# Fold of the attention weights: bias rows formed by vector sums, GpSimd's weight splits moved, second stage prepared at other points

**Trace summary.** The page is one execution under the profiler, slowest core; times in us unless marked ns, Lnnn a source line. Parts: engine busy times, 40 slices in busy tenths (PEclk is TensorE's granted clock), DMA queues, the critical chain, the costliest instruction groups (busy, mean ns, idle before and its releaser), DMA issues.

```text
span 648.3 us, 11295 instructions
## 1 busy us (share of the span) xinstructions
PE 639.7 (99%) x4023; PEld 559.0 (86%) x4023; DVE 454.5 (70%) x1271; ACT 239.4 (37%) x515; POOL 132.8 (20%) x263
## 2 busy tenths in 40 slices
PE   8999999999999999999999999999999999999998
PEld 4787888879787899999999998888889889889888
DVE  5977676767747376876876866777776767767553
ACT  5423233332324343434444444343332332333321
POOL 1213040332102323432332322211010110100100
DMA  7480011000000000000000000000000000000001
GB/s 248 135 261 1 2 51 48 2 1 0 1 0 1 1 1 1 2 2 1 1 2 1 2 2 1 1 2 1 8 27 33 1 32 32 0 32 0 33 1 66
DMA packets 17020, 16.73 MB, mean 26 GB/s; under 512 B 1744, under 2 KB 16464, under 8 KB 16976
## 3 DMA queue, kind: packets, MB, share of 16 engines
q1 hardware_dynamic: 15600, 14.33, 6.7%
q10 hardware_dynamic: 1376, 1.84, 0.8%
HBM read 11.96 MB, written 4.19 MB: 25 GB/s over the span
## 4 chain that ended last, share of the span: by engine, by line
PE 90%; DVE 5%; ACT 1%; DMA 1%; issue 1%; ACTq 0%; DVEq 0%
PE s L320 38%; PE q L768 20%; PE q L1517 8%; PE s L1490 7%; PE s L1438 3%; PE q L1438 3%; PE q L1504 3%; PE q L291 2%; DMA moe_raw_gu<-in_w_up 1%; PE q L300 1%; PE q L333 1%; DVE moe_gu L608 1%; DVE moe_hid L614 1%; DVE moe_h_lo L619 1%; PE s L1016 1%
## 5 line engine op out<-in xcount | busy, mean ns | idle before, releaser
L320 PE MATMUL s<-xt_hi,gu_hi 128*128 128x512 f32 x384 | 123.5, 402 | 0.0
L517 ACT ACTIVATE moe_h_hi<-moe_hid 128x512 fp32r<-128x512 f32 x96 | 60.7, 632 | 167.1 <-DVE moe_hid L614 166.7
L320 PE MATMUL s<-xt_lo,gu_hi 128*128 128x512 f32 x384 | 120.9, 395 | 0.1
L320 PE MATMUL s<-xt_hi,gu_lo 128*128 128x512 f32 x384 | 120.6, 395 | 0.0
L608 DVE TENSOR_TENSOR moe_gu<-moe_sg,s 128x512 f32<-128x512 f32 x96 | 65.7, 685 | 72.2 <-PE s L320 40.0
L768 PE MATMUL q<-dn_hi,moe_h_hi 128*128 128x256 f32 x384 | 109.5, 285 | 1.5 <-DVE moe_h_lo L619 1.2
L768 PE MATMUL q<-dn_hi,moe_h_lo 128*128 128x256 f32 x384 | 106.9, 278 | 0.0
L768 PE MATMUL q<-dn_lo,moe_h_hi 128*128 128x256 f32 x384 | 106.9, 278 | 0.0
L320 PEld LDWEIGHTS s<-xt_lo,gu_hi 128*128 128x128 f32 x384 | 72.0, 187 | 17.7 <-DVE xt_lo L248 0.4
L320 PEld LDWEIGHTS s<-xt_hi,gu_lo 128*128 128x128 f32 x384 | 72.0, 187 | 17.5
L320 PEld LDWEIGHTS s<-xt_hi,gu_hi 128*128 128x128 f32 x384 | 68.7, 188 | 15.2 <-issue 0.5
(11 more groups left out here) (228 smaller groups left out, 1064.6 us busy)
## 6 DMA issues: line engine op xcount, KB each, us to landing
x<-in_x SPq DMA_DIRECT2D x7, 512.0 KB, 3.5
out<-x SPq DMA_DIRECT2D x7, 512.0 KB, 2.9
moe_raw_gu<-in_wq SPq DMA_DIRECT2D x3, 512.0 KB, 7.7
moe_raw_gu<-in_proj SPq DMA_DIRECT2D x3, 512.0 KB, 4.7
wq_proj<-in_w_down SPq DMA_DIRECT2D x1, 768.0 KB, 10.8
moe_raw_gu<-in_w_gate ACTq DMA_DIRECT2D x1, 640.0 KB, 7.1
moe_raw_gu<-in_w_up ACTq DMA_DIRECT2D x1, 640.0 KB, 8.9
wk<-in_wk SPq DMA_DIRECT2D x1, 512.0 KB, 4.0
```

Source lines behind the costliest of these rows:

```text
L320: last = self.nc.tensor.matmul(out, self.w[a][:, k, block_of], b[:, par, k, :], start=i == 0, stop=i == len(terms) - 1)
L517: nc.scalar.activation(h_hi[:, par, fb, :], hid[:, fb % 2, :], ACT.Copy).then_inc(hi_done, 1)
```

**Timings so far.**

- median of 3 runs: 650.43 us (649.83 to 650.83)
- profiled execution, its own time: 650.07 us
- its span in the trace: 648.3 us
- TensorE (PE) busy: 639.7 us (99%)
- VectorE (DVE) busy: 454.5 us (70%)
- ScalarE (ACT) busy: 239.4 us (37%)
- GpSimd (POOL) busy: 132.8 us (20%)
- PE on the chain that ended last: 90% of the span
- VectorE on that chain: 5%

**Task.**

```python
# x: (4, 1024, 256) float32; D = 256, 8 experts of 96 features, top 2; 16 heads in 4 groups of 128
def moe_forward(x, w_gate_router, w_gate_proj, w_up_proj, w_down_proj):
    scores = jnp.einsum('bsd,ed->bse', x, w_gate_router)
    topk_scores, topk_idx = jax.lax.top_k(scores, TOP_K)
    topk_probs = jax.nn.softmax(topk_scores, axis=-1)
    weights = jnp.sum(topk_probs[..., None] * jax.nn.one_hot(topk_idx, E, dtype=x.dtype), axis=-2)
    gate = jnp.einsum('bsd,efd->bsef', x, w_gate_proj)
    up = jnp.einsum('bsd,efd->bsef', x, w_up_proj)
    hidden = jax.nn.silu(gate) * up
    return jnp.einsum('bsef,edf,bse->bsd', hidden, w_down_proj, weights)

def attention(x, WQ, bQ, WK, bK, WV, bV, proj):
    Q = x @ WQ.T + bQ                                       # 16 heads side by side, 2048 wide
    K = jnp.tile((x @ WK.T + bK).reshape(b, t, NG, HS), (1, 1, R, 1)).reshape(b, t, NH * HS)
    V = jnp.tile((x @ WV.T + bV).reshape(b, t, NG, HS), (1, 1, R, 1)).reshape(b, t, NH * HS)
    scores = jnp.where(causal[None], -jnp.inf, jnp.einsum('btd,bsd->bts', Q, K))
    attn = jax.nn.softmax(scores, axis=-1) / jnp.sqrt(jnp.float32(HS))
    return jnp.einsum('bts,bsd->btd', attn, V) @ proj

x = x + 0.5 * moe(layernorm(x))
x = x + attention(layernorm(x))
x = x + 0.5 * moe(layernorm(x))
```

**Patch.** The two bias rows are no longer products with a broadcast bias column. VectorE now forms, on each of the 128 partitions, the sum over the 4 groups of a bias value times a weight row: four dependent operations of 258 elements for bQ and WK, four of 256 for bV and proj, and four of 8 for bV and the routed proj. This is done in the last chunk of the first stage, the first two ahead of `gate_up(c, 2)`, together with the statistics of the attention's first four tiles. The rows are split once (ScalarE in `rows_high`, ahead of the last `silu`; VectorE in `rows_low`, behind the last chunk's last `low`), and TensorE multiplies a matrix of ones with each part: 2 products a row in place of 12. The first of these stands at the head of the fold, behind a wait for `rows_lo_done`. The normalisation moves to behind `weigh(c, 2)`, and GpSimd splits wk, wq, wv and the routed proj after it. In the attention the last step's scores stand earlier on TensorE, the first gate product of the next stage right behind the transposes of the step before, and VectorE prepares that stage after the step's maximum.

```diff
@@ -375,7 +375,7 @@
             raw_dn = fold.aw["raw_dn"]
             fold.parts_in((h_hi, h_lo), (xt_hi, xt_lo))
             raw_rt = sb("raw_rt", [P, KD, E])
-            fold.router_in(raw_rt, (xt_hi, xt_lo), sb)
+            fold.router_in(raw_rt, raw_gu, (xt_hi, xt_lo), sb)
             x_in = prep.x_in
             gate_in = [sem("gate0_in"), sem("gates_in")]
             up_in = [sem("up0_in"), sem("ups_in")]
@@ -485,9 +485,11 @@
                         nc.gpsimd.memset(as_f32(fold.ones), 1.0).then_inc(fold.ones_set, 1)
             prep.token_weights(pool, CHUNKS - 1, wb_made)
             if load is not None:
-                for n in ("proj", "bv", "bq", "wk", "wq", "wv", "proj_r"):
+                fold.part_low(pool, "proj")
+                after.rstd_of(pool, 0)
+                pool.wait_ge(after.xn_done, 1)
+                for n in ("wk", "wq", "wv", "proj_r"):
                     fold.part_low(pool, n)
-                after.rstd_of(pool, 0)
 
         @block.scalar
         def _(act):
@@ -524,6 +526,8 @@
                 hi(c, par, 0)
                 if first:
                     prep.xt_high(act, c + 1, 1 - par, 1, misc_ps)
+                if last and fold is not None:
+                    fold.part_high(act, "proj", [(folded, 2 * (R - 1))])
                 hi(c, par, 1)
                 if not last and not first:
                     prep.xt_high(act, c + 1, 1 - par, 0, misc_ps)
@@ -532,9 +536,7 @@
                     fold.router_high(act)
                     for k in range(KD):
                         fold.proj_t_high(act, k, misc_ps)
-                    fold.part_high(act, "bv", [(att_in, 16 * 9)])
-                    fold.part_high(act, "bq", [(bq_folded, R - 1)])
-                    fold.part_high(act, "wk", [(wk_ready, 2), (dn_made, CT * (CHUNKS - 1))])
+                    fold.part_high(act, "wk", [(att_in, 16 * 9), (wk_ready, 2), (dn_made, CT * (CHUNKS - 1))])
                     fold.part_high(act, "wq", [(folded, R - 1)])
                 silu(c, 2)
                 if not last and prep.carried is None:
@@ -549,6 +551,8 @@
                     fold.part_high(act, "wv", [(att_in, 16 * 9), (fold.proj_r_made, 1)])
                     fold.part_high(act, "proj_r", [(fold.proj_r_done, 1)])
                 hi(c, par, 4)
+                if last and fold is not None:
+                    fold.rows_high(act)
                 silu(c, 5)
                 hi(c, par, 5)
 
@@ -583,8 +587,6 @@
             with act.Fori(0, (CHUNKS - 2) // 2) as j:
                 chunk(2 * j + 1, 1, False)
                 chunk(2 * j + 2, 0, False)
-            if fold is not None:
-                fold.part_high(act, "proj", [(folded, 2 * (R - 1))])
             chunk(CHUNKS - 1, 1, True)
             if fold is not None:
                 fold.act(act)
@@ -656,10 +658,17 @@
                         prep.xt_low(dve, c + 1, 1 - par, k // (CT // KD), misc_ps)
                 if last and fold is not None:
                     fold.proj_t_low(dve, 1, misc_ps)
+                    for sem_, value in ((att_in, 16 * 9), (bq_folded, R - 1), (wk_ready, 2), (folded, 2 * (R - 1))):
+                        dve.wait_ge(sem_, value)
+                    after.statistics(dve, 0)
+                    fold.query_row(dve)
+                    fold.value_row(dve)
                 if not (isinstance(c, int) and c + 2 >= CHUNKS):
                     prep.statistics(dve, c + 2)
                 gate_up(c, 2)
                 weigh(c, 2)
+                if last and fold is not None:
+                    after.normalise(dve, 0)
                 gate_up(c, 3)
                 low(c, par, 2)
                 weigh(c, 3)
@@ -667,6 +676,7 @@
                     prep.top_two(dve, c + 1, misc_ps)
                 elif fold is not None:
                     fold.proj_routed(dve, misc_ps)
+                    fold.value_logits_row(dve)
                 gate_up(c, 4)
                 low(c, par, 3)
                 weigh(c, 4)
@@ -724,8 +734,7 @@
             chunk(CHUNKS - 1, 1, False, True)
             low(CHUNKS - 1, 1, FB - 1)
             if fold is not None:
-                after.statistics(dve, 0)
-                after.normalise(dve, 0)
+                fold.rows_low(dve)
                 fold.dve(dve, ident)
             else:
                 for k in range(CT - KD, CT):
@@ -896,21 +905,24 @@
         self.y_bias, self.v_bias = sb("y_bias", [P, KD]), sb("v_bias", [P, self.SHIFT + 1])
         self.made, self.high, self.pad = sem("fold_made"), sem("fold_high"), sem("fold_pad")
         self.parts = {n: (sb(f"{n}_hi", [P, NG, c], F32R), sb(f"{n}_lo", [P, NG, c], F32R))
-                      for n, c in (("proj", XW), ("bv", 1), ("bq", 1))}
+                      for n, c in (("proj", XW),)}
         hi, lo = self.parts["proj"]
         self.parts["proj"], self.parts["proj_r"] = (hi, lo), (hi[:, :, D:XW], lo[:, :, D:XW])
         self.proj_r = sb("proj_r", [P, NG, E])
-        names = ("wk", "wv", "wq", "proj", "bv", "bq", "proj_r")
+        names = ("wk", "wv", "wq", "proj", "proj_r")
         self.diag = sb("fold_diag", [P, D])
         self.row_made, self.row_read = sem("row_made"), sem("row_read")
         self.ones_set, self.router_summed = sem("router_ones_set"), sem("router_summed")
         self.centred, self.router_hi_done, self.router_lo_done = (sem(f"router_{n}") for n in ("centred", "hi_done", "lo_done"))
         self.proj_t_made, self.proj_t_hi_done, self.proj_t_lo_done = (sem(f"proj_t_{n}") for n in ("made", "hi_done", "lo_done"))
         self.proj_r_made, self.proj_r_done = sem("proj_r_made"), sem("proj_r_done")
+        self.rows_done, self.rows_hi_done, self.rows_lo_done = sem("rows_done"), sem("rows_hi_done"), sem("rows_lo_done")
         self.part_hi, self.part_lo = ({n: sem(f"{n}_{which}_done") for n in names} for which in ("hi", "lo"))
 
     def parts_in(self, h, xt):
 
+        c0 = NG * (self.KW + D)
+        self.rows_hi, self.rows_lo = (t[:, 0, :, :].rearrange("p f n -> p (f n)")[:, c0:c0 + self.KW + XW] for t in h)
         for n, c0, c in (("wk", 0, self.KW), ("wq", NG * self.KW, D)):
             self.parts[n] = tuple(t[:, 0, :, :].rearrange("p f n -> p (f n)")[:, c0:c0 + NG * c]
                                   .rearrange("p (g d) -> p g d", g=NG) for t in h)
@@ -918,10 +930,6 @@
 
     def raw(self, n):
 
-        if n == "bv":
-            return self.aw[n][:, :].rearrange("p (g o) -> p g o", o=1)
-        if n == "bq":
-            return self.aw[n][:, 0, :].rearrange("p (g o) -> p g o", o=1)
         if n == "proj_r":
             return self.proj_r[:, :, :]
         return self.aw[n][:, :, :]
@@ -930,8 +938,9 @@
         hi, lo = self.parts[n]
         return (hi[:, :, 0:D], lo[:, :, 0:D]) if n == "proj" else (hi[:, :, :], lo[:, :, :])
 
-    def router_in(self, raw_rt, xt, sb):
-
+    def router_in(self, raw_rt, raw_gu, xt, sb):
+
+        self.rows = raw_gu[:, :, :].rearrange("p k n -> p (k n)")[:, 0:self.KW + XW]
         self.proj_t_hi, self.proj_t_lo = (t[:, 0, :, :] for t in xt)
         ones = sb("ones", [P, P], F32R)
         self.ones = ones[:, :]
@@ -999,6 +1008,40 @@
         parts = bank[:, 0:NG * 2 * E].rearrange("p (g a e) -> p g e a", a=2, e=E)
         self.nc.vector.tensor_reduce(self.proj_r[:, :, :], parts, AX.X, ALU.add).then_inc(self.proj_r_done, 1)
 
+    def add_rows(self, dve, out, weights, scale):
+
+        for g in range(NG):
+            if g == 0:
+                ins = self.nc.vector.tensor_scalar(out, weights(g), scale(g), None, ALU.mult)
+            else:
+                dve.wait_ge(self.rows_done, self.rows_n)
+                ins = self.nc.vector.scalar_tensor_tensor(out, weights(g), scale(g), out, ALU.mult, ALU.add)
+            self.rows_n += 1
+            ins.then_inc(self.rows_done, 1)
+
+    def query_row(self, dve):
+
+        self.rows_n = 0
+        bq, wk = self.aw["bq"], self.aw["wk"]
+        self.add_rows(dve, self.rows[:, 0:self.KW], lambda g: wk[:, g, :], lambda g: bq[:, 0, g:g + 1])
+
+    def value_row(self, dve):
+        bv, proj = self.aw["bv"], self.aw["proj"]
+        self.add_rows(dve, self.rows[:, self.KW:self.KW + D], lambda g: proj[:, g, :], lambda g: bv[:, g:g + 1])
+
+    def value_logits_row(self, dve):
+        bv = self.aw["bv"]
+        dve.wait_ge(self.proj_r_done, 1)
+        self.add_rows(dve, self.rows[:, self.KW + D:], lambda g: self.proj_r[:, g, :], lambda g: bv[:, g:g + 1])
+
+    def rows_high(self, act):
+        act.wait_ge(self.rows_done, 3 * NG)
+        self.nc.scalar.activation(self.rows_hi, self.rows, ACT.Copy).then_inc(self.rows_hi_done, 1)
+
+    def rows_low(self, dve):
+        dve.wait_ge(self.rows_hi_done, 1)
+        self.nc.vector.tensor_tensor(self.rows_lo, self.rows, as_f32(self.rows_hi), ALU.subtract).then_inc(self.rows_lo_done, 1)
+
     def part_high(self, act, n, arrived):
         for summed_or_loaded in arrived:
             act.wait_ge(*summed_or_loaded)
@@ -1023,20 +1066,21 @@
 
```

(40 more changed lines are left out.)

**Outcome.** Slower: a run takes 1.2% more time than it did.

The changed kernel takes 658.02 us (median of 4 runs, 657.84 to 658.67) against 650.48 us for the kernel before in the same comparison: a ratio of 1.0116, 95% interval 1.0102 to 1.0129. That is 7.5 us slower; the prediction was 654.1 us with a range up to 656.2. The profiled execution of the changed kernel took 658.15 us.

What follows compares the result with a forecast made beforehand. TensorE, busy 99% of the span, was taken to set the time: 650.4 + 7.3 (idle ahead of the fold) - 2.4 (20 products fewer) - 1.2 (end of the attention) = 654.1 us, range 651.5 to 656.2.

Steps and rivals of the forecast that it cites:

- TensorE bounds the stretch, and 20 products less save 2.4 us: At the fold: TensorE never waits, its 72 products run 0.12 us each, and 20 fewer take 2.4 us off the path.
- The wait at the head of the fold exists: At the fold's head TensorE waits for the rows' low part, which VectorE makes only behind the last chunk's last split.
- The length of the wait: Ahead of the fold: last split some 3 us later, row split about 0.7 us more, TensorE idle about 7.3 us.
- third gate times up: On VectorE in the last chunk: 5.7 us of added work meets a 1.88 us gap, so this product slips nearly 4 us.
- The end of the attention: Most of TensorE's 1.4 us wait for exponentials goes, a short new wait before the last transposes is likely; 1.2 us gained.

**Why the prediction had the direction right and the size wrong.**

The main cause of the 7.5 us: the bias rows, as VectorE now forms them, stand at the head of the fold on TensorE, and TensorE waits 11.8 us for them with 48 products behind it that don't need them. With the rows alone turned back into products and all else of the change kept, the kernel took 648.71 us in place of 658.02; with the rows left to VectorE but their products moved behind the matrices', it took 652.29. Even then TensorE waited 5.6 us ahead of the fold, for a PSUM bank that the same late chain of VectorE frees.

- **TensorE bounds the stretch, and 20 products less save 2.4 us.** Right. The products that are left stand 0.12 us apart once the clock is back, as before, and 20 of those are 2.4 us.
- **The wait at the head of the fold exists, because the rows' low part comes behind VectorE's last split.** Right. TensorE was ready at 228.0 us and the row split ended at 239.6.
- **The length of the wait, forecast as about 7.3 us.** This is the step that failed; it was 11.8 us. The forecast had VectorE's last split end some 3 us later than before and the row split 0.7 us behind it, with TensorE ready when it had been before. Measured, the last split ended 6.0 us later (239.01 in place of 232.97 us), and TensorE was ready 1.3 us sooner. The forecast left out what GpSimd does to VectorE, and it had no term for the four sums on 8 columns. The change moves GpSimd's splits of wk, wq and wv behind the normalisation, that is into the stretch in which VectorE's chain now decides when TensorE goes on. A VectorE split took 2.56 us instead of 0.69, and the four operations on 8 columns took 4.3 us instead of 1.0. With GpSimd's three splits cut to a few columns these fell back to 0.68 and 1.0 us, the wait to 6.6 us, and the time to 653.80 us. The Trainium skill, page "SBUF — State Buffer", section "SBUF: two separate sides", states that VectorE and GpSimd share a pair of SBUF ports under an exclusive lock, taken for a whole instruction by GpSimd or by a VectorE operation that runs in a 2-port mode or, against a GpSimd instruction that reads SBUF, has two SBUF inputs, while the other waits. The traces agree: the slowed operations ended within 0.6 us of the end of GpSimd's instruction, and those that read PSUM were not slowed (0.67 us).
- **That the wait without GpSimd's splits, 6.6 us, lies near the forecast of 7.3, is partly luck.** There the last split ended only 1.1 us later than before, not 3, and TensorE was ready 1.1 us sooner, which the forecast didn't have. It let the third gate times up slip by nearly 4 us; in the changed kernel this slipped by 2.0 (221.67 in place of 219.72 us). The extra work on VectorE was near what was counted, but the split ahead of it ended 1.5 us sooner than before.
- **The clock.** Missed altogether. The granted clock went to 0.50 (1.2 of 2.4 GHz) while TensorE stood idle, and the fold's first 17 products ran at 0.215 us each, 17 × 0.095 = 1.6 us lost. With TensorE kept busy by 50 spare products in the wait, the clock stayed at 1.00, the fold took 6.4 us in place of 8.1, and the kernel took 656.26 us, 1.8 us less.
- **The end of the attention, forecast as 1.2 us gained.** Right in kind, too large: by itself this part gained 0.7 us (650.32 to 649.64 us), because 1.4 us of waits went and about 1.0 us of new ones came.
- **Not in the forecast:** ScalarE's high part of proj moved into the last chunk, and GpSimd's split of it with it. Before, that split ran beside a VectorE split, which took 1.89 us instead of 0.69 and for which TensorE then waited 0.8 us; this wait is gone in the changed kernel. The kernel with the rows as products keeps this and the attention's part, and is 1.6 us faster than the kernel before, of which the attention's part is 0.7. That the rest is the move of proj was not tried by itself. The lines of before:

```profile
203.80 2.39 POOL L1011 TENSOR_TENSOR proj_lo<-wq_proj,proj_hi 128x1024 fp32r<-128x1024 f32 x1 [4.04 <-ACT proj_hi L1006]
204.84 1.89 DVE L619 TENSOR_TENSOR moe_h_lo<-moe_hid,moe_h_hi 128x512 fp32r<-128x512 f32 x1
```

By the two traces TensorE came to the fold 1.3 us sooner, waited 11.8 us, and made the fold in 8.1 us in place of 8.6 (2.4 saved, 1.8 lost at its start at half clock): 11.8 - 1.3 - 2.4 + 1.8 = 9.9 us, by which the first transposes of the attention began later (247.86 in place of 237.92). Of the 1.3 us, 0.8 are the wait for the VectorE split that went, and the rest is mostly slightly shorter products in the first mixture. The end of the attention gave back some 0.9 of the 9.9 us, and the second mixture of experts 1.0, which leaves the 8.0 us between the two spans.

**What to carry to other kernels.**

Work that is cheap on one engine is dear when an in-order engine waits for it at the head of a group: put the products that need the late operand last in the group, and look for what its producer must finish first. Here even that order (652.29 us) stayed behind the one that leaves the rows on TensorE (648.71). When an operation is moved onto VectorE's deciding chain, or GpSimd's work next to it, price VectorE's SBUF-to-SBUF operations with GpSimd's instructions running beside them, down to those of 8 columns. And add to a wait of TensorE of some microseconds what it costs afterwards at half clock.

**What the runs showed of the hardware beyond what was expected.**

A VectorE operation on 8 columns per partition, 0.23 us by itself, took 1.48 us while GpSimd ran a split of 2.82 us: the loss was what was left of GpSimd's instruction, however small VectorE's was. The profile shows it as the operation's own busy time, and in the chain twice as "issue" (2.35 and 2.21 us), not as a wait for GpSimd, so it is found by laying the two timelines side by side.

An idle stretch of 5.6 us of TensorE cost about as much clock as one of 11.8 us: in both cases the granted clock was 0.50 when work came back, the first 15 or 17 products ran at 0.215 us each, and the fold's 52 products took 7.9 and 8.1 us, against 6.4 us at full clock.

One thing stays open. In the second mixture of experts, whose products the change leaves alone, two groups of 18 products of the down projection in nearly every chunk took 2.05 to 2.06 us each in the changed kernel and in the three kernels made from it by moving products, cutting splits or keeping TensorE busy, and 2.12 us in the kernel before, in the one with the attention's part alone and in the one with the rows as products. This is most of the 1.0 us that the second mixture gave back, and some such groups of the first mixture are shorter in the changed kernel too. The kernels with 2.12 us are those that still have the split buffers for bv and bq; whether the place of the buffers or of the code does it was not tried.
